# The left-over 18 rows of layer 0 made once for four groups instead of once for two, in a three-layer CIN tower on one core

## The chip, the cores and the metric

One core of one Trainium2 chip runs the whole program. The metric is device time of one execution in microseconds (us); lower is better.

## The reference, cut to what matters

1024 samples each look up 39 rows of 16 numbers (`e`, samples x fields x depth). Three layers of a compressed interaction network follow, then a small dense tower.

```python
B, F0, D = (512, 39, 16)          # the batch of the inputs is 1024
CIN = [128, 128, 128]
def _cin_layer(X0, Xi, W, b):     # Wr: 128 x 39 x Fi
    return jnp.einsum('hjk,bjd,bkd->bhd', Wr, X0, Xi) + b[None, :, None]
X0 = Xi = e
for W, b in Ws:
    Xi = _cin_layer(X0, Xi, W, b)
    res.append(Xi.sum(axis=2))
z = jnp.concatenate(res, axis=1)
h = jnp.maximum(jnp.concatenate([z, dense_ctx], axis=1) @ W_top1 + b_top1, 0.0)
h = jnp.maximum(h @ W_top2 + b_top2, 0.0)
y = h @ W_top3
```

Layer 0 has X0 on both sides, so it needs the products of the 39 fields by pairs, 780 of them. The kernel makes 768 rows of products (6 x 128) in one place and the pairs that are left in 18 rows more. These 18 rows are the "rest", and the change is about them.

## The kernel before, in words

A tile is 128 samples; there are 8 tiles. A tile has 16 groups of 8 samples (8 samples x depth 16 = 128 columns), and a quarter of a tile is 4 groups. The text calls the work of one group index i on every engine **body i**. Each engine's instructions stand in an order written out by hand, and semaphores tie them together.

What each engine does in body i:

- **TensorE (PE)**: ten chunks (`ORDER`, places c = 0 to 9), each three matmuls of up to 512 columns for layer 1. Five chunks go to ScalarE (`y_act`, two banks, group i) and five to VectorE (`y_dve`, three banks, group i-1). A bank is filled again only when its reader is through with it. Between chunks stand the seven matmuls of layer 0 for the next pair of groups (`layer0`, places c = 4, 6, 8 of an even body and c = 0 to 3 of an odd body), the last of which reads `z_rest`; one matmul of layer 2's first half (`g_matmul`); and in bodies 2 to 5 layer 2's second half and the dense tower of the tile before (`layer2`, 39 matmuls in body 2, `top1` in body 3, `top2` in body 4, `top3` in body 5).
- **ScalarE (ACT)**: scales its five chunks into `scaled`, four instructions each (`scale`, m = 0 to 4), and copies `g_ps` (`g_copy`). In an odd body it writes `x1_hi` after m = 2.
- **GpSimd (POOL)**: adds the five scaled chunks with four adds of 128 x 512 (line 415), with two or three gathers for the next tile between them in most bodies.
- **VectorE (DVE)**: 19 multiply-adds of 128 x 128 (line 693), one `products` of 128 x 768 (tile `z`, line 639) for the group four ahead, one reduction (`x2`, line 701), and in an odd body `x1_low` and `res0_sum`.

The rest is made in three steps, in this kernel for a pair of groups in each even body. `rest_products` (DVE, line 651) multiplies two 18 x 256 pieces of `x_lay` into `rest_z`. `z_high` (ACT, lines 466 and 467) rounds `rest_z` twice into `z_rest`. `z_low` (DVE, line 657) writes the difference of the two. Their places are: `rest_products` right behind `products`; `z_high` behind the scaling of chunk m = 2; `z_low` behind the multiply-adds of chunks 1 and 2. SyncE's `lay_out` of a quarter waits for the `products` and the `rest_products` of the quarter two before it.

Ahead of the loop, `first_fill` (PE) and `first_copy` (ACT and DVE) build the first quarter of `x_lay` from seven banks, and the first `products`, rest and layer 0 follow.

Of the kernel before, what the change touches and what calls it, by code (L numbers as in the profile page):

```python
# [121 lines left out]
def dlrm_cin_kernel(nc, tables, ids, dense_t, w0a, w0b, rest_a, rest_b, b0, w1_t, b1, w2_t, b2,  # L122
                    wt1, bt1, wt2, bt2, wt3, identity, spreads, row_mask, turned, out):
    ctx = ExitStack()
    with ctx:
# [36 lines left out]
        rest_z = sb("rest_z", [REST, PAIR * P])  # L162
        z_rest = sb("z_rest", [REST_ROWS, PAIR * P], F32R)
# [131 lines left out]
        def _(sp):  # L295
# [25 lines left out]
            def lay_out(t, q):  # L321
# [3 lines left out]
                wait(sp, s_rest_z, t, PPT, QG // PAIR * (q - 1))  # L325
# [122 lines left out]
        def _(act):  # L448
# [104 lines left out]
            def body(t, first, last):  # L553
                for i in range(GPT):
# [3 lines left out]
                    for m in range(AC):  # L558
# [3 lines left out]
                        if m == 2 and i % PAIR == 0 and not (last and i + PAIR >= GPT):  # L562
                            z_high(t, i // PAIR + 1)
# [53 lines left out]
        def _(dve):  # L617
# [26 lines left out]
            def rest_products(t, pair):  # L644

                i = PAIR * pair
                q = i // QG
# [1 line left out]
                wait(dve, s_zlo, t, PPT, pair - 1)
                both = slice(i % QG * P, (i % QG + PAIR) * P)  # L650
                nc.vector.tensor_tensor(rest_z[:, :], x_lay[0:REST, q % 2, NA + NB, both],  # L651
                                        x_lay[0:REST, q % 2, NA + NB + 1, both], ALU.mult).then_inc(s_rest_z, 1)

            def z_low(t, pair):

                wait(dve, s_zhi, t, PPT, pair + 1)
# [47 lines left out]
            def body(t, first, last):  # L704
                for i in range(GPT):
# [5 lines left out]
                    if i % PAIR == 0 and not (last and i + PAIR >= GPT):  # L711
                        rest_products(t, i // PAIR + 1)
# [5 lines left out]
                    if i % PAIR == 0 and not (last and i + PAIR >= GPT):  # L718
# [362 lines left out]
```

## Time and profile before

| what | value |
|---|---|
| median of 3 runs | 1395.46 us (1394.75 to 1395.92) |
| the profiled execution | 1397.94 us |
| its span, first to last instruction | 1396.0 us |
| tiles 1 to 6, each | 161.9 to 166.0 us |
| granted TensorE clock, mean | 0.994 |

The profiled execution is 1.9 us outside its span and 2.5 us above the median. A body is measured here from the end of one `x2` reduction on DVE to the end of the next; body 2 of tile 3 ends at 600.82 us, for example.

### The profile page before, as it was taken

The numbers are of one execution on the slowest core, as the hardware profiler recorded it, in microseconds if no ns is written. First come the engines' busy times: TensorE is split into PE (matmuls) and PEld (weight loads), VectorE is DVE, ScalarE is ACT, GpSimd is POOL, SyncE is SP. The second block draws the span as 40 slices with busy tenths as digits, with TensorE's granted clock in tenths as the row PEclk, the third lists the DMA queues.
The fourth block names the chain that finished last, engine by engine and source line by source line (L and its number), as shares of the span: only waits on it lengthen the run. The fifth ranks groups of instructions, "written<-read, shape, count | busy, mean of one in ns | idle before, by whom it ended". The sixth has DMA issues, their size and how long they took to land.

```text
span 1396.0 us, 23063 instructions
## 1 busy us (share of the span) xinstructions
PE 1305.9 (94%) x6196; PEld 1045.0 (75%) x6196; DVE 1195.7 (86%) x2981; ACT 887.3 (64%) x2984; POOL 1033.3 (74%) x850
## 2 busy tenths in 40 slices
PE   0689998999999999999999999999999999999998
PEld 0567776887778777887778877788778877788777
DVE  2269999699996999789997899969998799978994
ACT  1156766576675767566665667757675676756773
POOL 7778788678885788777886788867887678844652
PEclk9899999999999999999999999999999999999999
DMA  6121221122110311112111221113111121111000
GB/s 227 29 65 44 43 53 31 38 53 60 44 38 17 64 45 45 45 26 57 38 40 45 52 57 35 40 22 67 47 45 44 23 57 38 45 43 41 6 1 1
DMA packets 100718, 63.18 MB, mean 45 GB/s; under 512 B 71852, under 2 KB 78264, under 8 KB 99933
## 3 DMA queue, kind: packets, MB, share of 16 engines
q1 hardware_dynamic: 89900, 58.95, 16.0%
q0 software_dynamic: 10688, 2.76, 2.6%
q8 instruction: 50, 0.82, 0.3%
q14 instruction: 80, 0.66, 0.2%
HBM read 13.92 MB, written 2.24 MB: 12 GB/s over the span
## 4 chain that ended last, share of the span: by engine, by line
PE 45%; DVE 28%; POOL 11%; issue 8%; ACT 7%; DMA 0%; DVEq 0%; POOLq 0%; ACTq 0%
PE y_act L828 15%; PE y_dve L828 13%; DVE parts L693 12%; DVE z L639 7%; POOL parts L415 6%; PE cin L819 5%; PE misc L862 5%; ACT scaled L486 5%; DVE rest_z L651 5%; POOL emb_first L402 3%; PE g_ps L852 3%; POOL emb L402 2%; DVE x L701 2%; PE misc L873 1%; ACT g_sb L475 1%
## 5 line engine op out<-in xcount | busy, mean ns | idle before, releaser
L486 ACT ACTIVATE scaled<-y_act,x_bd 128x128 f32<-128x128 f32 x2560 | 721.5, 384 | 253.0 <-PE y_act L828 231.9
L693 DVE SCALAR_TENSOR_TENSOR parts<-y_dve,x_bd,parts 128x128 f32<-128x128 f32 x2432 | 667.0, 340 | 118.2 <-PE y_dve L828 104.7
L415 POOL TENSOR_TENSOR parts<-parts,scaled 128x512 f32<-128x512 f32 x384 | 543.6, 1416 | 204.7 <-ACT scaled L486 185.8
L828 PE MATMUL y_act<-w_hi,x_hi 128*128 128x512 f32 x640 | 327.3, 511 | 20.0 <-ACT scaled L486 11.1
L402 POOL DMA_INDIRECT emb<-in_tbl,ids_tile x295 | 286.4, 971 | 50.7 <-POOL parts L415 22.6
L828 PE MATMUL y_dve<-w_hi,x_hi 128*128 128x512 f32 (+1 forms) x640 | 269.2, 421 | 17.1 <-DVE parts L693 17.1
L828 PE MATMUL y_act<-w_hi,x_lo 128*128 128x512 f32 x640 | 253.1, 395 | 0.0
L828 PE MATMUL y_act<-w_lo,x_hi 128*128 128x512 f32 x640 | 253.0, 395 | 0.0
L828 PE MATMUL y_dve<-w_hi,x_lo 128*128 128x512 f32 (+1 forms) x640 | 244.1, 381 | 0.0
L828 PE MATMUL y_dve<-w_lo,x_hi 128*128 128x512 f32 (+1 forms) x640 | 243.8, 381 | 0.0
L819 PE MATMUL cin<-z,w 128*128 128x256 f32 x768 | 229.4, 382 | 0.0
L415 POOL TENSOR_TENSOR parts<-scaled 128x512 f32<-128x512 f32 x128 | 165.0, 1289 | 68.6 <-DVE x L701 39.6
L639 DVE TENSOR_TENSOR z<-x_lay 128x768 f32<-128x768 f32 x128 | 199.8, 1562 | 0.8 <-issue 0.7
L828 PEld LDWEIGHTS y_act<-w_hi,x_hi 128*128 128x128 f32 x640 | 120.8, 189 | 89.2 <-ACT scaled L486 34.7
L819 PEld LDWEIGHTS cin<-z,w 128*128 128x128 f32 x768 | 146.2, 191 | 33.0
L701 DVE TENSOR_REDUCE x<-parts 128x128 f32<-128x640 f32 x128 | 166.6, 1301 | 4.4
L828 PEld LDWEIGHTS y_dve<-w_hi,x_hi 128*128 128x128 f32 x640 | 120.5, 188 | 59.6 <-DVE parts L693 32.4
L828 PEld LDWEIGHTS y_act<-w_hi,x_lo 128*128 128x128 f32 x640 | 120.5, 188 | 27.9
L828 PEld LDWEIGHTS y_dve<-w_hi,x_lo 128*128 128x128 f32 x640 | 120.2, 188 | 21.9
L828 PEld LDWEIGHTS y_act<-w_lo,x_hi 128*128 128x128 f32 x640 | 121.6, 190 | 17.9
L828 PEld LDWEIGHTS y_dve<-w_lo,x_hi 128*128 128x128 f32 x640 | 120.9, 189 | 18.1
L466 ACT CAST z_rest<-rest_z 18x256 fp32r<-18x256 f32 x64 | 25.8, 402 | 168.9 <-DVE rest_z L651 168.9
(101 smaller groups left out, 939.5 us busy)
## 6 DMA issues: line engine op xcount, KB each, us to landing
x_lay<-x_f SPq DMA_DIRECT2D x465, 78.0 KB
emb<-in_tbl,ids_tile POOLq DMA_INDIRECT x295
x_diag<-x_bd SPq DMA_DIRECT2D x256, 9.8 KB
x_lay<-x_f SPq DMA_DIRECT2D x155, 22.0 KB
g_sb<-in_w_t SPq DMA_DIRECT2D x1, 2496.0 KB, 16.6
w<-in_w_t SPq DMA_DIRECT2D x1, 2496.0 KB, 22.3
x_lay<-x_f SPq DMA_DIRECT2D x62, 36.0 KB
turned<-emb SPq DMA_DIRECT2D x7, 312.0 KB, 5.2
```

The source lines that it names most:

```text
L402: nc.gpsimd.indirect_dma_start(out=to[:, f * D:(f + 1) * D], out_offset=None, in_=tables[f], in_offset=bass.IndirectOffsetOnAxis(ap=indice ...
L415: nc.gpsimd.tensor_tensor(out_, a, b, ALU.add).then_inc(s_pool, 1)
L466: nc.scalar.copy(z_rest[HI:HI + REST, :], rest_z[:, :])
L486: ins = nc.scalar.activation(to[:, k * H:(k + 1) * H], y_act[(AC * i + m) % ACT_BANKS][:, k * H:(k + 1) * H], ACT.Copy, scale=x_bd[:, i, j ...
L639: nc.vector.tensor_tensor(to[:, 0:KT, :].rearrange("r (m n) c -> r m n c", m=NA), lay[:, 0:NA, :].unsqueeze(2).broadcast_to([P, NA, NB, P] ...
L651: nc.vector.tensor_tensor(rest_z[:, :], x_lay[0:REST, q % 2, NA + NB, both], x_lay[0:REST, q % 2, NA + NB + 1, both], ALU.mult).then_inc(s ...
L693: nc.vector.scalar_tensor_tensor(out=acc, in0=bank[:, k * H:(k + 1) * H], scalar=x_bd[:, i, j:j + 1], in1=acc, op0=ALU.mult, op1=ALU.add). ...
L701: nc.vector.tensor_reduce(x2[:, i % 2, :], parts[:, first:first + JC + 1, :].rearrange("p s h -> p h s"), AX_X, ALU.add).then_inc(s_x2, 1)
L819: nc.tensor.matmul(cin0, w0[:, k, :], z[:, pair % 2, k, :], start=(k == 0), stop=False)
L828: ins = nc.tensor.matmul(bank[:, 0:hi - lo], x[:, i % 4 * P:(i % 4 + 1) * P], w[:, lo:hi], start=(p == 0), stop=(p == 2))
L852: nc.tensor.matmul(g_ps[:, 0:GB * FJ], x2[:, i % 2, :], x_diag[:, q % 2, i % QG, :, :], start=True, stop=True).then_inc(s_g, 1)
L862: ins = nc.tensor.matmul(misc[:, 0:P], w2[:, j, :], g_sb[:, j, :], start=(j == 0), stop=(j == F - 1))
```

## The change

`rest_z` and `z_rest` are 512 columns wide instead of 256. The three steps are made once for four groups, each on 18 x 512: `rest_products` in bodies 1, 5, 9, 13 behind `products`; `z_high` in the same bodies, behind the last scaling (m = 4); `z_low` in the body after, behind the multiply-adds of chunks 1 and 2. PE reads half of `z_rest` for each pair. At the start the seven fills are dealt out in another way (`FIRST_FILLS`): ACT copies five banks and DVE two, where they copied four and three.

```diff
-        rest_z = sb("rest_z", [REST, PAIR * P])
-        z_rest = sb("z_rest", [REST_ROWS, PAIR * P], F32R)
+        rest_z = sb("rest_z", [REST, QC])
+        z_rest = sb("z_rest", [REST_ROWS, QC], F32R)
...
-                wait(sp, s_rest_z, t, PPT, QG // PAIR * (q - 1))
+                wait(sp, s_rest_z, t, QUARTERS, q - 1)
...
-            def z_high(t, pair):
-
-                wait(act, s_rest_z, t, PPT, pair + 1)
-                wait(act, s_cin0, t, PPT, pair)
+            def z_high(t, q):
+
+                wait(act, s_rest_z, t, QUARTERS, q + 1)
+                wait(act, s_cin0, t, PPT, QG // PAIR * q)
...
-                        if m == 2 and i % PAIR == 0 and not (last and i + PAIR >= GPT):
-                            z_high(t, i // PAIR + 1)
+                        if m == 4 and i % QG == 1 and not (last and i + QG >= GPT):
+                            z_high(t, i // QG + 1)
...
-            def rest_products(t, pair):
-
-                i = PAIR * pair
-                q = i // QG
+            def rest_products(t, q):
+
                 wait(dve, s_lay[q % 2], t, 16 * LAYOUTS * QUARTERS // 2, 16 * LAYOUTS * (q // 2 + q % 2))
...
-                    if i % PAIR == 0 and not (last and i + PAIR >= GPT):
-                        rest_products(t, i // PAIR + 1)
+                    if i % QG == 1 and not (last and i + QG >= GPT):
+                        rest_products(t, i // QG + 1)
...
-                    if i % PAIR == 0 and not (last and i + PAIR >= GPT):
-                        z_low(t, i // PAIR + 1)
+                    if i % QG == 2 and not (last and i + QG >= GPT):
+                        z_low(t, i // QG + 1)
...
-                    wait(pe, s_zlo, t, PPT, pair + 1)
-                    nc.tensor.matmul(cin0, w0_rest[:, :], z_rest[:, :], start=False, stop=True).then_inc(s_cin0, 1)
+                    wait(pe, s_zlo, t, QUARTERS, pair * PAIR // QG + 1)
+                    c = pair * PAIR % QG * P
+                    nc.tensor.matmul(cin0, w0_rest[:, :], z_rest[:, c:c + PAIR * P], start=False, stop=True).then_inc(s_cin0, 1)
```

On VectorE, body 4 of the first tile and the beginning of body 5, before (`parts` are the multiply-adds, `x<-parts` the reduction that ends a body):

```order
L693 SCALAR_TENSOR_TENSOR parts<-y_dve,x_bd,parts 128x128 x4
L639 TENSOR_TENSOR z<-x_lay 128x6x128
L651 TENSOR_TENSOR rest_z<-x_lay 18x256
L693 SCALAR_TENSOR_TENSOR parts<-y_dve,x_bd,parts 128x128 x8
L657 TENSOR_TENSOR z_rest<-rest_z,z_rest 18x256
L693 SCALAR_TENSOR_TENSOR parts<-y_dve,x_bd,parts 128x128 x7
L701 TENSOR_REDUCE x<-parts 128x128
L693 SCALAR_TENSOR_TENSOR parts<-y_dve,x_bd,parts 128x128 x4
L639 TENSOR_TENSOR z<-x_lay 128x6x128
L693 SCALAR_TENSOR_TENSOR parts<-y_dve,x_bd,parts 128x128 x8
L676 SCALAR_TENSOR_TENSOR x_lo<-cin,b_sb,x_hi 128x256
L668 TENSOR_REDUCE res<-cin 128x16
```

The same engine in the changed kernel, bodies 4 and 5 of the first tile:

```order
L689 SCALAR_TENSOR_TENSOR parts<-y_dve,x_bd,parts 128x128 x4
L638 TENSOR_TENSOR z<-x_lay 128x6x128
L689 SCALAR_TENSOR_TENSOR parts<-y_dve,x_bd,parts 128x128 x15
L697 TENSOR_REDUCE x<-parts 128x128
L689 SCALAR_TENSOR_TENSOR parts<-y_dve,x_bd,parts 128x128 x4
L638 TENSOR_TENSOR z<-x_lay 128x6x128
L647 TENSOR_TENSOR rest_z<-x_lay 18x512
L689 SCALAR_TENSOR_TENSOR parts<-y_dve,x_bd,parts 128x128 x8
L672 SCALAR_TENSOR_TENSOR x_lo<-cin,b_sb,x_hi 128x256
L664 TENSOR_REDUCE res<-cin 128x16
L689 SCALAR_TENSOR_TENSOR parts<-y_dve,x_bd,parts 128x128 x7
L697 TENSOR_REDUCE x<-parts 128x128
```

Body 4 has lost both small instructions, and body 5 has one of 18 x 512 behind `z`. The difference (`z_rest`) stands alone in body 6.

On ScalarE, from body 4 on in the first tile, before (`scaled` x4 is one chunk):

```order
L466 CAST z_rest<-rest_z 18x256
L467 CAST z_rest<-rest_z 18x256
L486 ACTIVATE scaled<-y_act,x_bd 128x128 x4
L475 COPY g_sb<-g_ps 128x8x40
L486 ACTIVATE scaled<-y_act,x_bd 128x128 x16
L460 ACTIVATE x_hi<-cin,b_sb 128x256
L486 ACTIVATE scaled<-y_act,x_bd 128x128 x4
L475 COPY g_sb<-g_ps 128x8x40
L486 ACTIVATE scaled<-y_act,x_bd 128x128 x16
```

The same stretch in the changed kernel, from the copy of `g_ps` in body 4 on:

```order
L475 COPY g_sb<-g_ps 128x8x40
L486 ACTIVATE scaled<-y_act,x_bd 128x128 x16
L460 ACTIVATE x_hi<-cin,b_sb 128x256
L486 ACTIVATE scaled<-y_act,x_bd 128x128 x4
L475 COPY g_sb<-g_ps 128x8x40
L486 ACTIVATE scaled<-y_act,x_bd 128x128 x4
L466 CAST z_rest<-rest_z 18x512
L467 CAST z_rest<-rest_z 18x512
L486 ACTIVATE scaled<-y_act,x_bd 128x128 x16
```

The two casts are gone from the middle of the even body and stand behind the last chunk of the odd body 5, before the first chunk of body 6.

## Rows read from the trace of the kernel before

**Rows 1.** The page: busy time, share of the span and instructions of each engine

```profile
PE 1305.9 (94%) x6196; PEld 1045.0 (75%) x6196; DVE 1195.7 (86%) x2981; ACT 887.3 (64%) x2984; POOL 1033.3 (74%) x850
```

**Rows 2.** Stretches (bodies 4, 12, 13 of tile 3): us, PE, PEld, DVE, ACT, POOL busy

```profile
612.74:623.94 11.20, 11.20 (x60) 9.59 (x58) 11.04 (x24) 8.07 (x28) 8.09 (x7) 1.00 0.17 41
...
691.03:700.81 9.78, 9.48 (x43) 7.35 (x41) 9.68 (x24) 6.93 (x24) 7.92 (x7) 1.00 0.17 42
700.81:709.65 8.84, 8.84 (x40) 7.04 (x39) 8.56 (x24) 6.60 (x23) 7.72 (x8) 1.00 0.34 89
```

**Rows 3.** Groups of DVE, 623.94 to 747.51 us (body 5 to the next tile's body 1)

```profile
L693 DVE SCALAR_TENSOR_TENSOR parts<-y_dve,x_bd,parts 128x128 f32<-128x128 f32 x247 | 67.6, 339 | 3.3 <-PE y_dve L828 2.5 <-POOL parts L415 0.6
L639 DVE TENSOR_TENSOR z<-x_lay 128x768 f32<-128x768 f32 x13 | 21.2, 1628 | 0.0
...
L651 DVE TENSOR_TENSOR rest_z<-x_lay 18x256 f32<-18x256 f32 x6 | 9.0, 1501 | 0.0
L657 DVE TENSOR_TENSOR z_rest<-rest_z,z_rest 18x256 fp32r<-18x256 f32 x6 | 3.6, 608 | 0.2
```

**Rows 4.** Timeline of DVE in an even body (body 12 of tile 3)

```profile
691.99 1.61 DVE L639 TENSOR_TENSOR z<-x_lay 128x768 f32<-128x768 f32 x1
693.52 1.50 DVE L651 TENSOR_TENSOR rest_z<-x_lay 18x256 f32<-18x256 f32 x1
...
697.12 0.42 DVE L657 TENSOR_TENSOR z_rest<-rest_z,z_rest 18x256 fp32r<-18x256 f32 x1
```

**Rows 5.** Timeline of POOL in the same body

```profile
692.91 1.83 POOL L415 TENSOR_TENSOR parts<-parts,scaled 128x512 f32<-128x512 f32 x1
...
697.12 2.98 POOL L415 TENSOR_TENSOR parts<-parts,scaled 128x512 f32<-128x512 f32 x2 [1.26 <-ACT scaled L486]
```

**Rows 6.** Timeline of ACT: the cast in the same body, the last chunk of body 13

```profile
695.05 0.41 ACT L466 CAST z_rest<-rest_z 18x256 fp32r<-18x256 f32 x1 [2.72 <-DVE rest_z L651]
...
705.47 1.17 ACT L486 ACTIVATE scaled<-y_act,x_bd 128x128 f32<-128x128 f32 x4
```

**Rows 7.** Instructions by line over the run: ns min/median/max

```profile
L651 DVE TENSOR_TENSOR rest_z<-x_lay x64: 405/1499/1514, 65.1 to 1341.9; 18x256 f32<-18x256 f32 x64
...
L639 DVE TENSOR_TENSOR z<-x_lay x128: 940/1558/2119, 65.4 to 1333.1; 128x768 f32<-128x768 f32 x128
...
L415 POOL TENSOR_TENSOR parts<-parts,scaled x384: 1270/1300/1843, 81.6 to 1370.2; 128x512 f32<-128x512 f32 x192
```

**Rows 8.** Stretches of rest_z alone (DVE, ACT): bodies 4 and 6 of tile 3

```profile
612.74:623.94 11.20, 2.88 (x2) 0.81 (x2) 1.00 0.17 41
...
633.43:643.94 10.51, 3.07 (x2) 0.81 (x2) 1.00 0.37 53
```

**Rows 9.** Groups of DVE before the loop, 50 to 86 us, POOL making no adds

```profile
L639 DVE TENSOR_TENSOR z<-x_lay 128x768 f32<-128x768 f32 x5 | 4.6, 950 | 0.8 <-issue 0.7
...
L651 DVE TENSOR_TENSOR rest_z<-x_lay 18x256 f32<-18x256 f32 x2 | 0.8, 409 | 0.1
```

**Rows 10.** Groups of DVE in tile 0, 95.91 to 255.34 us

```profile
L639 DVE TENSOR_TENSOR z<-x_lay 128x768 f32<-128x768 f32 x16 | 29.9, 1870 | 0.0
...
L651 DVE TENSOR_TENSOR rest_z<-x_lay 18x256 f32<-18x256 f32 x8 | 12.0, 1501 | 0.0
L657 DVE TENSOR_TENSOR z_rest<-rest_z,z_rest 18x256 fp32r<-18x256 f32 x8 | 5.6, 701 | 0.3
```

**Rows 11.** The chain that ended last, in a stretch without waits of PE

```profile
616.16 0.54 PE g_ps L852 x2
616.69 0.70 PE y_act L828 x3
...
618.08 0.43 PE cin L819 x2
...
620.33 0.52 PE y_dve L828 x3
```

**Rows 12.** Timeline of PE before the loop

```profile
75.19 0.47 PE L822 MATMUL cin<-z_rest,w_rest 82*128 82x256 f32 x1
```

More of the change, by code:

```diff
@@ L267, in first_parts @@
         def first_parts(m):
-            if m == 3:
-                return [(LAYS - 1, 0), (LAYS - 1, 1)]
-            return [(m % 4 * 2 + k, m // 4) for k in range(2)]
+            return FIRST_FILLS[m]
         def first_copy(copy, m, written):
-            if m == 3:
-                copy(x_lay[:, 0, LAYS - 1, :], first_banks[m][:, :]).then_inc(written, 1)
+            (lay, half), (other, _) = first_parts(m)
+            if lay == other:
+                copy(x_lay[:, 0, lay, :], first_banks[m][:, :]).then_inc(written, 1)
             else:
-                lay, half = first_parts(m)[0]
                 cols = slice(half * PAIR * P, (half + 1) * PAIR * P)
@@ L642, in products, with z_low @@
                                         ALU.mult).then_inc(s_z, 1)
-            def rest_products(t, pair):
-                i = PAIR * pair
-                q = i // QG
+            def rest_products(t, q):
                 wait(dve, s_lay[q % 2], t, 16 * LAYOUTS * QUARTERS // 2, 16 * LAYOUTS * (q // 2 + q % 2))
[L649 to L656, printed above, removed]
+                wait(dve, s_zlo, t, QUARTERS, q)
+                nc.vector.tensor_tensor(rest_z[:, :], x_lay[0:REST, q % 2, NA + NB, :],
+                                        x_lay[0:REST, q % 2, NA + NB + 1, :], ALU.mult).then_inc(s_rest_z, 1)
+            def z_low(t, q):
+                wait(dve, s_zhi, t, QUARTERS, q + 1)
                 nc.vector.tensor_tensor(z_rest[LO:LO + REST, :], rest_z[:, :],
@@ L754, in _ @@
             wrap()
-            for i in range(0, ZLEAD, PAIR):
-                for m in (1, 3) if i == 0 else (5,):
-                    dve.wait_ge(s_spread, m + 1)
-                    first_copy(nc.vector.tensor_copy, m, s_first_dve)
-                dve.wait_ge(s_first_act, 2 if i == 0 else 4)
-                dve.wait_ge(s_first_dve, 2 if i == 0 else 3)
-                if i == 0:
-                    rest_products(0, 0)
-                products(0, i)
-                products(0, i + 1)
-                if i == 0:
-                    z_low(0, 0)
-                    for half in range(2):
-                        x_bd_first(half)
-                else:
-                    x1_low(0, 0)
-                    res0_sum(0, 0)
+            for m in (1, 3):
+                dve.wait_ge(s_spread, m + 1)
+                first_copy(nc.vector.tensor_copy, m, s_first_dve)
+            dve.wait_ge(s_first_act, 2)
+            dve.wait_ge(s_first_dve, 1)
+            products(0, 0)
+            products(0, 1)
+            dve.wait_ge(s_first_act, 3)
+            dve.wait_ge(s_first_dve, 2)
+            rest_products(0, 0)
+            for half in range(2):
+                x_bd_first(half)
+            z_low(0, 0)
+            dve.wait_ge(s_first_act, 5)
+            products(0, 2)
+            products(0, 3)
+            x1_low(0, 0)
+            res0_sum(0, 0)
             dve.wait_ge(s_bias, 2)
@@ L990, in _ @@
                 layer0(0, 0, k)
[L992 to L993 removed]
+            pe.wait_ge(s_first_act, 5)
+            pe.wait_ge(s_first_dve, 2)
             pe.wait_ge(s_xbd, 2)
```

9 lines of the change are left out of this document (4 added, 5 removed).

## The prediction

> **What bounds the kernel now.** First the page [rows 1]: PE is busy 94% of the span, DVE 86%, POOL 74%, ACT 64%. That alone would make PE the bound, but a busy PE is also one that is fed late, so I went on to the stretches of single bodies [rows 2]. An even body such as 12 takes 9.78 us and DVE is busy for 9.68 of them; the odd body 13 takes 8.84 with DVE busy for 8.56. PE's own need can be summed from a stretch of the chain without a wait [rows 11]: five chunks of 0.70, four of 0.70, one of 0.52, 0.54 for `g_ps` and three layer 0 matmuls of 0.43, together 8.65 us a body. So odd bodies run close to PE's pace, and even bodies run about 1 us above it, at DVE's. In bodies 2, 3 and 4 PE has the dense work of the tile before on top. In body 4 this is eight short matmuls, and still DVE is busy for 11.04 of 11.20 us [rows 2]. I take bodies 4 to 15, 0 and 1 as DVE's, and 2 and 3 as PE's.
>
> What DVE spends there stands in the groups of a 123.6 us stretch of thirteen bodies [rows 3]: six `rest_z` at 1501 ns, six `z_rest` at 608 ns, thirteen `z` at 1628 ns, and about 3.5 us idle. The small ones are far dearer than their size. Before the loop, where POOL adds nothing, `rest_z` takes 409 ns and `z` 950 ns [rows 9]; in the loop the median `rest_z` takes 1499 ns and the longest 1514 [rows 7]. The timelines show why. `z` runs from 691.99 to about 693.5 [rows 4]. A POOL add issued at 692.91 takes 1.83 us where the median add takes 1.30 [rows 7], so it stood until `z` was done and ended at 694.74 [rows 5]. `rest_z`, issued at 693.52 [rows 4], then ends at 695.02, which is 0.28 us after that add: it had waited for POOL. The third step meets POOL too. In body 12 it wins a dead heat at 697.12 and takes 0.42 us while the add beside it is held up [rows 4, 5]; in body 6 it loses, and the two small instructions cost 3.07 us together [rows 8], that is 1.57 for the third step.
>
> The Trainium skill, page "SBUF — State Buffer", section "Who interferes with whom", says that a DVE instruction with two SBUF inputs contends with a GpSimd instruction that reads SBUF, and that the one issued second is blocked for the whole of the first. By that rule a 512-column step would wait exactly as long as a 256-column one, and the trace agrees as far as it goes: the waits above end with the add and do not scale with the columns.
>
> A second cost is on ACT. In order behind chunk m = 2 it waits for `rest_z`: 2.72 us in body 12 [rows 6]. Meanwhile chunk m = 3 is not scaled, POOL's next add waits 1.26 us for it [rows 5], and PE is idle in even bodies only: 9.48 busy of 9.78, against all of 8.84 in the odd one [rows 2].
>
> **The change, part by part.** *One small step on DVE.* No row shows 18 x 512. From the unblocked rows, 409 ns for 256 columns and 950 for 768, a column costs 1.06 ns, so 512 columns cost 0.27 us more than 256: 0.68 us free [rows 9]. The Trainium skill, page "VectorE: DVE Perf Modes", section "The TRN2 errata — SBUF-src ops pay a fixed extra latency per instruction", gives (N+151)/0.96 for an fp32 `tensor_tensor`, an estimate of 0.69 us here; the sum would differ by less than 1 us over the run.
>
> `rest_products` stays right behind `z`, where it nearly always finds an add in its way, so I take 1.50 + 0.27 = 1.77 us; its bounds are 0.68 (never blocked) and 1.79 (from the maximum of 1.514) [rows 7]. `z_low` moves to another body, away from the dead heat with POOL. I take today's mean plus the columns, 0.61 + 0.27 = 0.88; the bounds are 0.68 and 1.57 + 0.27 = 1.84 [rows 3, 8].
>
> *The stretch of thirteen bodies* (5 to 15, 0, 1). Out: 9.0 + 3.6 = 12.6 us [rows 3]. In: four `rest_z` (bodies 5, 9, 13, 1) 7.1 and three `z_rest` (6, 10, 14) 2.6, together 9.7. DVE gains 2.9. The fourth `z_rest`, in body 2, lies in PE's stretch and is covered by DVE's waits for PE there; without that cover it would cost 0.88 a tile.
>
> *Body 4* loses both steps, 2.88 us [rows 8]. PE needs 8.65 and eight matmuls of half the columns of a layer 0 matmul for `top2`, an estimate of 0.22 each, 10.4 us; so only 0.8 of the 2.88 is gained before PE takes over.
>
> *ACT's casts.* Two of 0.41 us for two groups become two for four [rows 6]. One costs between 0.41 (nothing for the columns) and 0.82 (twice); I take 0.6. ACT is busy for about 7 us of 9 to 10 [rows 2], so its own time hides. What counts is the place. In an odd body the last chunk's scaling runs from 705.47 to 706.64 [rows 6], while DVE's body began at 700.81 [rows 2]; four multiply-adds of 67.6 / 247 = 0.27 and a `z` of 1.63 bring it to 703.5 [rows 3], so a `rest_z` of 1.77 behind them would be done by about 705.3. The wait of 2.7 us on ACT should be gone, and with it most of POOL's 1.26 and PE's gap. Behind the casts stand the four scalings of the next body's m = 0, delayed by about 1.2 us; PE can go on for two chunks meanwhile. I value the freed order at 1.0 us a tile, out of the 3.5 us for which DVE is idle in the stretch; the bounds are 0 and 2.5, what DVE there waits for PE [rows 3].
>
> *SyncE.* Of the two waits of `lay_out` the one on `rest_products` is now met earlier, so the layout of a quarter is released one body sooner, behind `products`. DVE never waits for a layout in the loop, so this costs and brings nothing.
>
> *The start.* PE runs without a gap from the first fill to the rest's matmul at 75.19 [rows 12]. The new deal delays `z_low` to about 72.2 (last copy, two casts of 0.6, one step of 0.68), 3 us early. I cost it at nothing; if that cover failed, it would be the part above 3 us, once.
>
> *Sum.* Tiles 1 to 6: 2.9 + 0.8 + 1.0 = 4.7 each, 28 us. Tile 0 has no dense work before it: 12.0 + 5.6 = 17.6 us out [rows 10], 4 x 1.77 + 4 x 0.97 = 11.0 in (its `z_rest` average 0.70 today), 6.6, of which I take 5.5, as its gathers are denser and POOL is nearer. Tile 7 makes no rest for groups after its last, so its share is smaller: 3.5 us, an estimate from 4.7 by its ten bodies of this kind instead of fourteen. Together 37 us. The profiled execution was 1397.94 us, so it becomes 1361; the median lies 2.5 below it, so I predict **1359 us**.
>
> **The rivals.** *DVE is freed more than that.* If `rest_z` and `z_low` find POOL out of the way, the steps cost 0.68 each: 4.8 us in, not 9.7, so a tile gains 7.8 + 0.8, six tiles 52, tile 0 12, tile 7 4: 1395.5 - 68 = 1327. PE's 8.65 a body allows that. Against it: behind `z` an add has always been queued in DVE's bodies [rows 7]. A half of it, 1343, is the likely form. Chance 0.14.
>
> *New dead heats.* `z_low` meets an add every time: 1.84 instead of 0.88, and no freed order. Then a tile gains 0.8 alone, tile 0 17.6 - 14.5 = 3.1, tile 7 about 2: 10 us, 1385. Today the mean of 0.61 between 0.42 and 1.57 says that about one in six is blocked that way [rows 3, 8]. Chance of something between this and the forecast, 1372 to 1390: 0.22.
>
> *`z` is blocked more (the other side).* `z` takes 0.95 us free and up to 2.12 [rows 7, 9]; its mean of 1628 ns [rows 3] depends on when POOL's adds come, and these move with ACT. If all thirteen `z` of a stretch are hit as the worst are, at 2.1, that is 0.47 x 13 = 6.1 us against a gain of 4.7: six tiles 8 us slower, tile 0 and 7 back to nothing: 1404. It decides from a mean `z` of 1628 + 4700 / 13 = 1990 ns on. For it: `z` already averages 1870 in tile 0 [rows 10]. A longer step also holds POOL up longer, by the 0.27 us of its columns, on up to eight adds a tile. The Trainium skill's page "SBUF — State Buffer", section "Who interferes with whom", has the block last for the whole of the instruction that came first, whichever engine it is on; by that rule the 0.27 is paid in full. Chance 0.08.
>
> *The gain is off the path.* DVE's time is saved, but ACT or POOL hold the pace: within 3 us of before. Against it: DVE is busy for 97% of those bodies, POOL for 7.9 of 9.8 [rows 2]. Chance 0.04.
>
> **How the numbers follow.** The forecast itself (1350 to 1372) has 0.52. A difference of 0.2% is about what a measurement of this kernel can tell from none. Faster: 0.14 + 0.22 + 0.52 = 0.88; same 0.04; slower 0.08. The range leaves out the far ends of the first rival and the slower cases: 1341 to 1388.
>
> **What would show it.** Right: `rest_z` 32 times at about 1.77 us, `z_rest` at 0.7 to 1.1, ACT's wait for `rest_z`, 2.72 us in body 12 now, below 0.5 in most bodies, bodies with i % 4 = 1 the longest at 10 to 10.5 us and those with i % 4 = 0 near 8.7. Wrong: a mean `z` over 1.8 us, ACT's wait merely moved, or even bodies as long as before.

## The result: 1377.25 us, half of the forecast gain

| kernel | median of the runs | span of the profiled execution | its own time |
|---|---|---|---|
| before | 1395.11 us (1393.57 to 1395.92, 4 runs) | 1396.0 | 1397.94 |
| changed | 1377.25 us (1376.87 to 1378.63, 4 runs) | 1375.1 | 1376.87 |

The ratio is 0.9875, 95% interval 0.9858 to 0.9892. The changed kernel is 17.9 us faster. It was predicted at 1359 us, 36 us faster, with a range of 1341 to 1388.

From the end of the first `x2` reduction to that of the last, with a tile counted up to the end of the next tile's body 0, the time divides like this (before, changed): tile 0 149.4 and 141.3 us; tiles 1 to 6, 163.79 and 161.13 each; tile 7 150.9 and 151.3. The first `x2` ends at 97.22 us instead of 95.91, and behind the last one stand 18.5 us instead of 17.1. So tile 0 gave 8.1 us, the six full tiles 16.0, and 3.1 were lost at the two ends and in tile 7. The sum is the 20.9 us between the two spans. The 1.4 us at the tail need not be the change's doing: they go with a lower granted clock, which two executions of another kernel of this case have and have not (last section).

The profile after, first its page: span, busy times, then the chain that ended last.

```profile
span 1375.1 us, 22872 instructions
...
PE 1292.0 (94%) x6196; PEld 1055.5 (77%) x6196; DVE 1145.5 (83%) x2916; ACT 890.4 (65%) x2921; POOL 1034.8 (75%) x850
...
PE 77%; DVE 11%; POOL 6%; issue 3%; ACT 2%; DMA 0%; DVEq 0%; POOLq 0%; ACTq 0%
```

DVE has lost 50 us of work [rows 1] and the kernel 21 us of span. The chain now runs on PE for 77%, where it was 45% before, and on DVE for 11% instead of 28%.

The groups of DVE in the stretch that answers to [rows 3], 612.13 to 733.90 us, again thirteen bodies (busy, mean ns of one, idle before and its releasers):

```profile
L689 DVE SCALAR_TENSOR_TENSOR parts<-y_dve,x_bd,parts 128x128 f32<-128x128 f32 x247 | 67.1, 337 | 5.0 <-PE y_dve L825 4.8
L638 DVE TENSOR_TENSOR z<-x_lay 128x768 f32<-128x768 f32 x13 | 19.4, 1496 | 0.0
...
L647 DVE TENSOR_TENSOR rest_z<-x_lay 18x512 f32<-18x512 f32 x4 | 6.0, 1506 | 0.0
L653 DVE TENSOR_TENSOR z_rest<-rest_z,z_rest 18x512 fp32r<-18x512 f32 x3 | 5.2, 1717 | 0.1
```

The rest costs DVE 11.2 us here where it cost 12.6 [rows 3], with seven steps instead of twelve. `z` fell from 1628 to 1496 ns, and DVE waits 4.8 us for PE where it waited 2.5. The stretch itself is 121.8 us long instead of 123.6.

Bodies 2, 4, 12, 13 and 14 of the same tile, in the view of [rows 2]:

```profile
572.99:590.07 17.08, 17.08 (x107) 15.29 (x106) 8.65 (x23) 7.91 (x27) 8.29 (x7) 1.00 0.02 2
601.70:612.13 10.43, 10.43 (x55) 8.94 (x54) 8.33 (x22) 6.81 (x24) 7.77 (x7) 1.00 0.27 71
677.98:686.34 8.36, 8.36 (x39) 6.99 (x38) 8.32 (x22) 5.89 (x21) 7.71 (x7) 1.00 0.32 87
686.34:697.03 10.69, 9.98 (x43) 7.45 (x42) 10.09 (x25) 8.20 (x28) 9.21 (x8) 1.00 0.18 37
697.03:706.59 9.56, 9.56 (x44) 7.90 (x44) 9.46 (x24) 6.39 (x22) 7.87 (x6) 1.00 0.04 3
```

Body 4 went from 11.20 to 10.43 us, the forecast 0.8. Body 12 is 1.4 us shorter, but body 13, which took 8.84 [rows 2], takes 10.69, and PE is idle in it for 0.7 us.

Now the waits. Of the kernel before, ScalarE's own (us in total, times, longest):

```profile
ACT scaled L486 <- PE y_act L828: 231.9, 230, 4.7
ACT z_rest L466 <- DVE rest_z L651: 168.9, 56, 4.8
```

The same view of the changed kernel, over all engines:

```profile
ACT scaled L486 <- PE y_act L825: 373.8, 335, 4.7
POOL parts L415 <- ACT scaled L486: 170.1, 143, 4.5
DVE parts L689 <- PE y_dve L825: 134.9, 134, 3.6
...
PEld y_act L825 <- DVE x_lo L672: 21.1, 27, 1.0
...
PE y_act L825 <- DVE x_lo L672: 13.9, 21, 1.2
```

DVE's wait for PE grew from 104.7 to 134.9 us. Of the 169 us in which ScalarE stood for `rest_z`, 1.1 are left. In their place it waits for PE, its source of work. POOL's wait for ScalarE, 202.6 us before, fell to 170.1. One of PE's own waits grew: the one for `x_lo`, which `x1_low` writes. It was 5.3 us in 12 waits (and 9.8 of its weight loads) and is 13.9 in 21 (21.1). The chain shows where it comes from, in body 9 of tile 3 (start, us, what):

```profile
649.18 0.71 PE y_dve L825 x3
...
651.04 1.43 DVE z L638
652.47 1.70 DVE rest_z L647
654.17 0.32 DVE parts L689 x2
...
656.24 0.40 DVE x_lo L672
656.64 0.04 issue
656.68 1.66 PE y_act L825 x6
```

In an odd body `x1_low` stands behind `z`, `rest_z` and eight multiply-adds, and PE's next chunk of layer 1 reads what it writes. `rest_z` has moved from bodies without an `x1_low` into bodies with one, right in front of it.

### The profile page after: what moved, and what is told of

Its sections match the earlier page's. It is cut to its first block, busy times and chain, and to the rows that moved or that the text cites. A ratio compares the mean times of both kernels' runs of the same rounds, so it can differ in the third digit from the quotient of the medians.

```text
span 1375.1 us, 22872 instructions
## 1 busy us (share of the span) xinstructions
PE 1292.0 (94%) x6196; PEld 1055.5 (77%) x6196; DVE 1145.5 (83%) x2916; ACT 890.4 (65%) x2921; POOL 1034.8 (75%) x850
## 4 chain that ended last, share of the span: by engine, by line
PE 77%; DVE 11%; POOL 6%; issue 3%; ACT 2%; DMA 0%; DVEq 0%; POOLq 0%; ACTq 0%
PE y_act L825 28%; PE y_dve L825 24%; PE cin L815 11%; PE misc L859 5%; DVE parts L689 5%; PE g_ps L849 4%; DVE z L638 3%; POOL emb_first L402 3%; DVE rest_z L647 3%; POOL parts L415 2%; ACT scaled L486 2%; PE misc L870 1%; POOL emb L402 1%; PE misc L880 1%; PE misc L795 1%
## 5 line engine op out<-in xcount | busy, mean ns | idle before, releaser
L689 DVE SCALAR_TENSOR_TENSOR parts<-y_dve,x_bd,parts 128x128 f32<-128x128 f32 x2432 | 663.6, 338 | 150.2 <-PE y_dve L825 134.9
L825 PE MATMUL y_act<-w_hi,x_hi 128*128 128x512 f32 x640 | 329.0, 514 | 19.0 <-DVE x_lo L672 13.9
L402 POOL DMA_INDIRECT emb<-in_tbl,ids_tile x295 | 292.3, 991 | 51.2 <-POOL parts L415 21.0
L825 PE MATMUL y_dve<-w_hi,x_hi 128*128 128x512 f32 (+1 forms) x640 | 273.9, 428 | 13.0 <-DVE parts L689 11.9
L638 DVE TENSOR_TENSOR z<-x_lay 128x768 f32<-128x768 f32 x128 | 188.6, 1475 | 0.8 <-issue 0.8
L825 PEld LDWEIGHTS y_act<-w_hi,x_hi 128*128 128x128 f32 x640 | 121.1, 189 | 64.9 <-DVE x_lo L672 21.1
L475 ACT COPY g_sb<-g_ps 128x320 f32<-128x320 f32 x128 | 96.7, 756 | 8.9 <-PE g_ps L849 8.9
```

Of the source, the lines that this page charges most:

```text
L402: nc.gpsimd.indirect_dma_start(out=to[:, f * D:(f + 1) * D], out_offset=None, in_=tables[f], in_offset=bass.IndirectOffsetOnAxis(ap=indice ...
L475: nc.scalar.copy(g_sb[:, :, GB * i:GB * i + GB].rearrange("k j b -> k b j"), g_ps[:, 0:GB * FJ].rearrange("k (b j) -> k b j", b=GB)).then_ ...
L638: nc.vector.tensor_tensor(to[:, 0:KT, :].rearrange("r (m n) c -> r m n c", m=NA), lay[:, 0:NA, :].unsqueeze(2).broadcast_to([P, NA, NB, P] ...
L689: nc.vector.scalar_tensor_tensor(out=acc, in0=bank[:, k * H:(k + 1) * H], scalar=x_bd[:, i, j:j + 1], in1=acc, op0=ALU.mult, op1=ALU.add). ...
L825: ins = nc.tensor.matmul(bank[:, 0:hi - lo], x[:, i % 4 * P:(i % 4 + 1) * P], w[:, lo:hi], start=(p == 0), stop=(p == 2))
```

## The experiments

Twelve runs were made in three batches on three chips, with 5 to 12 executions each; h1, h2 and h3 repeat the changed kernel, e4 and e8, so they are nine new kernels. Inside a batch the kernel before was run too, and its own median differs more than that of any other kernel: 1401.95 (1398.21 to 1405.04), 1393.26 (1391.53 to 1399.24) and 1398.89 us (1391.12 to 1403.09), while the changed kernel gave 1377.25 and 1376.83. The ratios are to the kernel before of the same batch. The last three columns are times between `x2` reductions in the profile.

| label | median us (lowest to highest) | ratio, 95% interval | tile 0 | tiles 1 to 6, each | tile 7 |
|---|---|---|---|---|---|
| e1_rest_z_body0 | 1369.17 (1367.77 to 1370.70) | 0.9766 [0.9750, 0.9782] | 141.7 | 160.25 | 150.4 |
| e2_rest_z_behind_x1_low | 1362.90 (1362.70 to 1364.31) | 0.9724 [0.9709, 0.9739] | 139.4 | 159.15 | 151.3 |
| e3_z_low_twice | 1399.36 (1397.61 to 1402.63) | 0.9985 [0.9975, 0.9995] | 142.4 | 164.67 | 151.3 |
| e4_before_z_high_later | 1363.58 (1363.14 to 1364.92) | 0.9727 [0.9712, 0.9743] | 141.2 | 159.61 | 148.7 |
| e5_e2_z_low_behind_chunk3 | 1362.26 (1361.63 to 1363.91) | 0.9782 [0.9768, 0.9795] | 138.5 | 159.08 | 151.2 |
| e6_no_rest_steps | 1354.34 (1352.97 to 1354.57) | 0.9717 [0.9704, 0.9731] | 135.9 | 158.16 | 152.0 |
| e7_z_high_behind_chunk2 | 1395.00 (1392.79 to 1397.62) | 1.0009 [1.0000, 1.0018] | 144.4 | 163.91 | 150.7 |
| e8_rest_z_body0_behind_chunk2 | 1361.16 (1359.93 to 1362.55) | 0.9769 [0.9756, 0.9782] | 140.5 | 159.03 | 150.7 |
| h1_changed_again | 1376.83 (1376.38 to 1378.03) | 0.9855 [0.9825, 0.9885] | 140.9 | 161.16 | 151.3 |
| h2_before_casts_behind_chunk3 | 1363.50 (1363.25 to 1364.56) | 0.9760 [0.9730, 0.9790] | 141.3 | 159.6 | 148.7 |
| h3_changed_both_moved | 1360.92 (1360.16 to 1361.50) | 0.9740 [0.9710, 0.9769] | 140.5 | 159.04 | 150.6 |
| h4_before_casts_behind_chunk4 | 1387.75 (1385.03 to 1388.72) | 0.9930 [0.9902, 0.9958] | 141.6 | 162.96 | 151.9 |

### First batch: where the missing half went

**e1.** `rest_products` goes into bodies 0, 4, 8, 12, where no `x1_low` stands.

```diff
-                    if i % QG == 1 and not (last and i + QG >= GPT):
+                    if i % QG == 0 and not (last and i + QG >= GPT):
                         rest_products(t, i // QG + 1)
```

> The changed kernel with rest_products moved one body earlier, from bodies 1, 5, 9, 13 to bodies 0, 4, 8, 12 (which have no x1_low); everything else as changed. Theory A (x1_low, for which PE's first chunk of the next pair waits, stands behind rest_z on VectorE; PE loses about 1 us each of 30 times): 1348 to 1356, the wait of PE for x_lo falls from 35 us to under 12. Rival B (VectorE's sum over four bodies is the bound, wherever the step stands): within 4 us of 1377. Rival C (the blocked z_rest of 2.0 us is what costs): within 6 us of 1377 unless z_rest gets shorter too.

It came out 8 us below the changed kernel. PE's waits for `x_lo` fell from 13.9 us in 21 to 1.8 in 2 (with those of its weight loads, from 35.0 to 5.5). `rest_z` still takes 1.77 us, but nothing that PE needs soon stands behind it. The wait went as theory A said, but the time missed its range of 1348 to 1356 by 13 us: the 30 us less of such waits were worth 8. The two rivals, within 4 or 6 us of 1377, are out as well.

**e2.** It stays in its bodies and stands behind `x1_low`; the casts go behind chunk m = 1 of the next body, so that they don't wait for it.

```diff
-                        if m == 4 and i % QG == 1 and not (last and i + QG >= GPT):
+                        if m == 1 and i % QG == 2 and not (last and i + QG >= GPT):
                             z_high(t, i // QG + 1)
...
-                    if i % QG == 1 and not (last and i + QG >= GPT):
-                        rest_products(t, i // QG + 1)
...
                         x1_low(t, (i + 1) // PAIR)
+                    if i % QG == 1 and not (last and i + QG >= GPT):
+                        rest_products(t, i // QG + 1)
```

> The changed kernel with rest_products in the same bodies (1, 5, 9, 13) but behind x1_low instead of behind products, and z_high two chunks later (behind m = 1 of the next body) so that ScalarE doesn't stand still for it. Theory A: x1_low is early again and the loss is gone, 1350 to 1360. Rival B: 1374 to 1380, since VectorE does the same work in the same body. If ScalarE or z_low stall instead (z_low comes 3 chunks after z_high), 1365 to 1375 with a new wait of VectorE for z_high.

It is 14.3 us below the changed kernel, by both the medians and the spans, and 3 above the range of theory A. Two places were changed here, `rest_products` and the casts; e1 is the cleaner test of the first. Bodies 2, 9 and 10 of its tile 3, same columns as above:

```profile
566.47:581.89 15.42, 15.42 (x94) 13.70 (x93) 8.66 (x22) 7.91 (x26) 8.29 (x7) 1.00 0.02 3
...
641.01:651.69 10.68, 9.70 (x43) 7.62 (x43) 9.86 (x26) 8.34 (x28) 9.31 (x8) 1.00 0.26 70
651.69:661.24 9.55, 9.55 (x44) 7.76 (x43) 9.45 (x24) 5.96 (x20) 7.86 (x6) 1.00 0.08 11
```

Body 2 fell from 17.08 to 15.42 us. There PE's dense work follows, and all of its lateness counts: in the changed kernel the chain in body 1 is the same as above, `z` 1.87, `rest_z` 1.70, `x_lo`. Bodies 9 and 10 did not move (10.69 and 9.55 before the edit), so the edit pays once a tile, around body 2, and not three times, which I had not expected. In body 9 DVE is busy for 0.3 us less than before the edit and the body is as long.

**e3.** One more difference of the same kind, into a tile that nobody reads, right ahead of `z_low`.

```diff
+                wait(dve, s_spare, t, QUARTERS, q)
+                nc.vector.tensor_tensor(spare[LO:LO + REST, :], rest_z[:, :],
+                                        z_rest[HI:HI + REST, :].bitcast(F32), ALU.subtract).then_inc(s_spare, 1)
                 nc.vector.tensor_tensor(z_rest[LO:LO + REST, :], rest_z[:, :],
```

> The changed kernel with z_low made twice in its body (once into a spare tile): 32 more steps of 18 x 512 on VectorE, 0.7 to 2.0 us each, 22 to 64 us of work. Theory A (VectorE has slack in bodies 2, 6, 10, 14, PE sets the pace there): at most 8 us slower than 1377. Rivals B and C (VectorE's sum, or the blocked z_rest, is the bound): 20 us or more slower.

Body 10 of its tile, timeline of DVE:

```profile
505.65 1.21 DVE L640 TENSOR_TENSOR z<-x_lay 128x768 f32<-128x768 f32 x1
506.79 2.15 DVE L694 SCALAR_TENSOR_TENSOR parts<-y_dve,x_bd,parts 128x128 f32<-128x128 f32 x8
508.96 2.02 DVE L656 TENSOR_TENSOR spare<-rest_z,z_rest 18x512 fp32r<-18x512 f32 x1
510.91 1.76 DVE L658 TENSOR_TENSOR z_rest<-rest_z,z_rest 18x512 fp32r<-18x512 f32 x1
```

Both are blocked, and the body grows from 9.55 to 11.24 us: 1.69 for a step of 1.76. In bodies 10 and 14 DVE has no slack. Over the run 32 more steps of 1.54 us on average are 49 us of work, and 22 us are lost: a step that is added costs what it takes in bodies 10 and 14, and less elsewhere.

**e4.** The kernel before, with one number changed: the casts one chunk later. VectorE is untouched and still makes both steps for every pair.

```diff
-                        if m == 2 and i % PAIR == 0 and not (last and i + PAIR >= GPT):
+                        if m == 3 and i % PAIR == 0 and not (last and i + PAIR >= GPT):
                             z_high(t, i // PAIR + 1)
```

> The kernel before with z_high one chunk later on ScalarE (behind m = 3 instead of m = 2), still once for two groups: ScalarE's wait for rest_z (169 us) should mostly go, VectorE's work stays. If the freed order on ScalarE is a part of the gain, 1385 to 1391; if VectorE's work alone set the even bodies, within 3 us of 1395.

1363.58 us: below the changed kernel by 14, within the range of e2, and 21 us below the 1385 to 1391 that I had put even for the case that the freed order counts. The waits that it changed:

```profile
POOL parts L415 <- ACT scaled L486: 152.8, 131, 4.5
...
ACT z_rest L466 <- DVE rest_z L651: 50.2, 48, 2.4
```

118 us less wait on ScalarE gave 34 us of span, and POOL's wait for ScalarE fell from 202.6 to 152.8 us with it. This run decides most of the question.

### Second batch: the wait put back, and the floor

**e7.** The changed kernel with its casts behind chunk m = 2, of the body in which `rest_z` is made. VectorE keeps its halved steps; ScalarE's wait is back.

```diff
-                        if m == 4 and i % QG == 1 and not (last and i + QG >= GPT):
+                        if m == 2 and i % QG == 1 and not (last and i + QG >= GPT):
                             z_high(t, i // QG + 1)
```

> The changed kernel with z_high put back behind the scaling of chunk m = 2 (in bodies 1, 5, 9, 13), so that ScalarE waits for rest_z in the middle of a body again, in one body of four instead of one of two; VectorE as changed. Theory F (ScalarE's wait for rest_z was what the kernel before paid, 34 us of span by the run with z_high one chunk later): about half of that comes back as a loss, ratio 0.996 to 1.002. If VectorE's work is all that counts: 0.986 to 0.989, as the changed kernel.

The whole gain is gone, as theory F expected: 1395.00 us, ratio 1.0009. POOL's wait for ScalarE is back at 202.7 us. Bodies 9 and 10 of tile 3 show how 48 us of wait on ScalarE, in 31 pieces, become 18 us of the kernel. ScalarE in body 9, then POOL, then DVE:

```profile
664.96 0.62 ACT L466 CAST z_rest<-rest_z 18x512 fp32r<-18x512 f32 x1 [1.64 <-DVE rest_z L647]
665.60 0.62 ACT L467 CAST z_rest<-rest_z 18x512 fp32r<-18x512 f32 x1
666.24 1.14 ACT L486 ACTIVATE scaled<-y_act,x_bd 128x128 f32<-128x128 f32 x4
```

```profile
667.46 1.28 POOL L415 TENSOR_TENSOR parts<-parts,scaled 128x512 f32<-128x512 f32 x1 [1.69 <-ACT scaled L486]
...
669.87 1.31 POOL L415 TENSOR_TENSOR parts<-parts,scaled 128x512 f32<-128x512 f32 x1
...
672.31 1.28 POOL L415 TENSOR_TENSOR parts<-scaled 128x512 f32<-128x512 f32 x1
```

```profile
671.28 1.12 DVE L689 SCALAR_TENSOR_TENSOR parts<-y_dve,x_bd,parts 128x128 f32<-128x128 f32 x4 [0.39 <-POOL parts L415]
672.32 2.10 DVE L638 TENSOR_TENSOR z<-x_lay 128x768 f32<-128x768 f32 x1
```

The casts wait 1.64 us, POOL's next add 1.69, and POOL is late for the rest of the body. Then DVE waits 0.39 for POOL's `parts`, and its next `z` is issued 0.01 us behind an add of POOL and takes 2.10 us. In the changed kernel the same `z` takes 1.23 (issued at 661.05, in front of an add at 661.61, which then took 1.81). 0.39 and 0.87 are 1.26 of the 1.37 us by which body 10 is longer (10.92 for 9.55).

**e6.** Both DVE steps are left out of the loop (one element is cleared instead, so that all waits stay). The casts stay.

```diff
-                nc.vector.tensor_tensor(rest_z[:, :], x_lay[0:REST, q % 2, NA + NB, :],
-                                        x_lay[0:REST, q % 2, NA + NB + 1, :], ALU.mult).then_inc(s_rest_z, 1)
...
+                else:
+                    nc.vector.memset(spare[0:1, 0:1], 0.0).then_inc(s_rest_z, 1)
...
```

> The changed kernel without rest_products and z_low in the loop (a memset of one element keeps each semaphore; the rest of the first quarter is used for all, so a part of layer 0 is left out). Gives what VectorE's two steps cost in the changed kernel, about 12.4 us of VectorE a tile. Theory D: 6 to 10 us a tile come back until PE's floor (about 152 to 155 us a tile), ratio 0.93 to 0.955. Theory E: the floor is reached already, ratio above 0.968.

DVE is busy for 79% and a tile takes 158.16 us. This is tile 3's window, whole:

```profile
549.62:707.71 158.09, 157.00 (x763) 129.50 (x762) 130.29 (x360) 110.17 (x365) 123.51 (x104) 1.00 0.20 46
```

PE is busy for 157.00 of 158.09 us, so with the other engines' order as it is, hardly more can come from DVE: with no rest at all on it, a tile gains 5.6 us against before, and e2, e4 and e8 already have 4.2 to 4.8 of them. That is theory E, and D's 6 to 10 us a tile are not there. My forecast of 4.7 a tile was nearly all that there was.

**e5.** e2, with the difference one chunk later, between chunks 3 and 4.

```diff
-                    if i % QG == 2 and not (last and i + QG >= GPT):
-                        z_low(t, i // QG + 1)
...
+                    if i % QG == 2 and not (last and i + QG >= GPT):
+                        z_low(t, i // QG + 1)
+                    if before:
```

> The kernel with rest_products behind x1_low and z_high two chunks later (ratio 0.972 to before), and in addition z_low one chunk later on VectorE (between the multiply-adds of chunks 3 and 4 instead of between 2 and 3), away from the POOL add that it always meets. Theory D (in bodies 5 to 1 VectorE's own cycles plus its waits for POOL adds set the pace): z_rest falls from 2.02 us to below 1.5 in bodies 10 and 14 and the time follows by up to 1.3 us each, ratio 0.958 to 0.968. Theory E (PE's floor is reached at 0.972): within 0.002 of 0.972.

`z_rest` takes 0.68 us in bodies 10 and 14 instead of 2.02, and the tile stays at 159.1. A part of the block came back in other steps (in most tiles `z` in body 9 takes 1.95 to 1.99 us instead of about 1.5 and `rest_z` 1.75 instead of 1.35, and the difference in body 2 takes 1.81 instead of 1.20). The rest became idle time: DVE is busy for 1.8 us less in tile 3, which is as long as in e2. So the theory that the blocked difference by itself costs the missing gain falls: what e3 adds in these bodies is paid, what e5 takes away is not given back. Their ratios differ only because the kernel before differs between the two batches.

**e8.** `rest_products` in bodies 0, 4, 8, 12 behind chunk 2, and the difference between chunks 3 and 4 of body 2, 6, 10, 14.

```diff
-                    if i % QG == 1 and not (last and i + QG >= GPT):
-                        rest_products(t, i // QG + 1)
...
+                    if i % QG == 0 and not (last and i + QG >= GPT):
+                        rest_products(t, i // QG + 1)
...
```

> The changed kernel with rest_products in bodies 0, 4, 8, 12 and behind the multiply-adds of chunk 2 instead of right behind products, and z_low between chunks 3 and 4 of the body after next. Both small steps leave the places where an add of POOL stands in their way. Theory D: rest_z at 0.7 to 1.3 us instead of 1.77, ratio 0.955 to 0.968. If an add is met there as well, 0.970 to 0.978.

The best of all complete kernels, at 1361.16 us, 16 below the changed one. But `rest_z` did not come free as theory D wanted: its median is 2.13 us, more than the 1.77 of the changed kernel, and the ratio of 0.977 is that of the other case, an add met there as well. So the fastest kernel has the most strongly blocked `rest_z` of all: where nothing urgent stands behind it, its length is not what sets the time.

### Third batch: the four side by side on one chip

> The changed kernel as it is, once more, so that the next three can be compared with it on one chip. Every theory expects what was measured: about 18 us below the kernel before (ratio 0.985 to 0.989, 1374 to 1379 us).

> The kernel before with its casts one chunk later (z_high behind m = 3), once more. If ScalarE's wait explains the whole gain, this is 10 to 18 us faster than the changed kernel on the same chip (1359 to 1367), although VectorE still makes both small steps for every pair. The theory that VectorE's saved steps bring the gain expects it to be slower than the changed kernel.

> The changed kernel with rest_z made in bodies 0, 4, 8, 12 behind chunk 2 and the difference between chunks 3 and 4, once more. If what VectorE's halved steps bring is nothing once ScalarE does not wait and TensorE is fed, it equals the kernel before with later casts within 3 us (1358 to 1364). If the halved steps still bring their 50 us of VectorE time partly, it is over 5 us faster than that one.

h2 is e4 and h3 is e8. Both came out as expected if ScalarE's wait explains the gain. On one chip the changed kernel takes 1376.83, the kernel before with later casts 1363.50, and the changed kernel with both steps moved 1360.92 us. No two of these ranges touch. The one-number edit beats the changed kernel by 13.3 us, with VectorE doing twice the number of small steps. The 2.6 us (0.2%) between the last two are all that the halved steps bring on top in the best place found for them, and of the 2.2 us between the two profiled spans 1.3 lie behind the last `x2`, where the granted clock differed. A full tile takes 159.59 us in h2 and 159.04 in h3.

DVE's groups in h2, in its own stretch of body 5 to the next body 1 (604.40 to 724.35 us), say why it is so little:

```profile
L639 DVE TENSOR_TENSOR z<-x_lay 128x768 f32<-128x768 f32 x13 | 19.5, 1496 | 0.0
...
L651 DVE TENSOR_TENSOR rest_z<-x_lay 18x256 f32<-18x256 f32 x6 | 9.0, 1502 | 0.0
...
L657 DVE TENSOR_TENSOR z_rest<-rest_z,z_rest 18x256 fp32r<-18x256 f32 x6 | 2.5, 418 | 0.2
```

With the casts later, the six differences cost 418 ns each instead of 608 [rows 3], and `z` falls to 1496 ns, exactly as in the changed kernel. The rest costs DVE 11.5 us here, in twelve steps; in the changed kernel 11.2, in seven. What looked like a gain of wide steps is the gain of casts that don't hold ScalarE up. That it passes through POOL is read from its waits and from the timeline of e7; no run delayed POOL alone.

**h4.** The same edit one step further: the casts behind chunk m = 4 in the kernel before.

```diff
-                        if m == 2 and i % PAIR == 0 and not (last and i + PAIR >= GPT):
+                        if m == 4 and i % PAIR == 0 and not (last and i + PAIR >= GPT):
```

> The kernel before with its casts two chunks later (z_high behind m = 4 in the same even bodies). ScalarE then waits for rest_z nowhere; but VectorE's z_low, behind chunks 1 and 2, would have to wait for the casts. If only ScalarE's wait matters, this is as fast as the casts behind m = 3 (1360 to 1366). If the wait then merely goes over to VectorE (casts at about 6.5 us of a body of 9.5, z_low wanted at about 6), VectorE loses 1 to 3 us in each even body: 1390 to 1480.

1387.75 us, 24 slower than one chunk earlier. DVE's waits:

```profile
DVE parts L693 <- PE y_dve L828: 76.9, 62, 3.5
DVE z_rest L657 <- ACT z_rest L467: 36.7, 24, 6.0
```

ScalarE's wait for `rest_z` is down to 3.0 us in 2 pieces; DVE waits for the casts instead, 36.7 us in 24 waits. It came out below the 1390 to 1480 that I had put for this case, because only 24 of the 64 differences wait. With one pair of casts for each pair of groups, only one of the three places that were tried is right.

## Why the prediction was wrong, step by step

The direction and most durations held. The sum did not: 17.9 us instead of 36. **The step that failed is the one that turned VectorE's saved time into time of the tile**: 2.9 us for the stretch of thirteen bodies and 0.8 for body 4, on the ground that all these bodies are DVE's. The tiles of four runs split what a full tile gained:

| from, to | what differs | tiles 1 to 6, each |
|---|---|---|
| before, e4 | the casts one chunk later, nothing on DVE | 163.79 to 159.61, 4.2 gained |
| e4, e2 | the wide steps, and `rest_z` behind `x1_low` | 159.61 to 159.15, 0.5 gained |
| e2, changed | `rest_z` in front of `x1_low`, the casts at m = 4 | 159.15 to 161.13, 2.0 lost |

So the 3.7 us that I took for DVE were worth about 0.5 once ScalarE did not wait, 2.0 us of loss stand in no term of my sum, and the freed order, which I put at 1.0, was worth 4.2. The last error hides a part of the other two. The 1377 measured lies inside my range of 1341 to 1388 by that luck. It also lies inside 1372 to 1390, the range of the rival that I called new dead heats; that rival had no gain from the freed order at all, so its number is no confirmation of it either.

- **The freed order, 1.0 us a tile: sized four times too low.** I took it out of DVE's 3.5 idle us and gave it an upper bound of 2.5. e4, which does nothing else, gives 4.2 us a tile, 8.2 in tile 0 and 2.2 in tile 7, and 34 us less span in all; e7, which takes it back in the changed kernel, costs 2.8 us a tile and all that the change had brought. My error was to look for its worth in DVE's idle time. It isn't there. When POOL's adds are late, DVE's own instructions grow: `z` 1628 against 1496 ns, the difference 608 against 418. Those I had booked as fixed durations of "before". The number that should have warned me was ScalarE's total of 168.9 us in 56 waits, of which I had read one, 2.72 us in body 12 [rows 6].
- **Out 12.6, in 9.7 on DVE.** Out was right. In was 11.2. `rest_z` came at 1.77 us in bodies 1, 9 and 13 as forecast, and at 0.67 in body 5. `z_rest` was put at 0.88 and came at a mean of 1.72 in this stretch, with 2.02 or 2.03 in bodies 10 and 14 (1.53 over the run). That is above my upper bound of 1.84, and the rival of new dead heats, the likeliest of those I rejected, was right on this part. The forecast 2.9 us of DVE's work shrank to 1.4 by it. e5 and e8 show that this size is not what cost the time.
- **The place of `rest_z`.** I said that it stays right behind `z`, which is so, and never named what is queued behind it in an odd body: `x1_low`, for which PE's next chunk waits. The chain now shows it. Out of its way the kernel is 14.3 us faster in e2, which moves the casts too, and 8 in e1. It is the part of the gain that the change did not keep.
- **Body 4, 0.8 us.** 0.77 measured, from 11.20 to 10.43 us. But e4, in which DVE keeps both steps there, has it at 10.76 already: more than half of the gain came with the casts.
- **ACT's casts, 0.6 us each, and the wait gone.** 0.602 and 0.617 us, and of ScalarE's wait for `rest_z` 1.1 us in 2 pieces is left over the whole run.
- **PE's pace.** I took 8.65 us a body. That counts the three layer 0 matmuls of an even body; an odd one has four, so the mean is 8.87 by my own rows [rows 11]. In e6 bodies 8 to 15, 0 and 1 take 8.94 on average, before 9.53. PE stood closer behind DVE than I had it: e6 needs 158.2 us a tile, so beyond e4's 159.6 only 1.5 us are left for anything that DVE saves. This ends the rival "DVE is freed more", 1327: with the steps gone altogether the kernel takes 1354.
- **Tile 0 and tile 7.** 5.5 forecast and 8.1 measured; 3.5 forecast and -0.4 measured. Tile 7 takes 150 to 152 us in nearly all kernels, 152.0 even in e6, so what DVE does there is off the path. e4's 148.7 is the only one that moved it; why isn't shown.
- **The start, at nothing.** The first `x2` ends 1.3 us later. It is body 1, which now holds a `rest_z` of 1.75 us. The fills themselves were covered as said.
- **`z` blocked more, the other side.** Its mean fell, to 1475 ns over the run. e7, though, shows this rival at work: a little lateness of POOL makes `z` cost 2.10 in place of 1.23.

The predicted places of the long and short bodies came out in the main: of those with i % 4 = 1, bodies 9 and 13 take 10.7 us and body 1 takes 11.2, above the 10 to 10.5 that I gave, while body 5 takes 10.2; bodies 8, 12 and 0 are at 8.0 to 8.4. What stays open: why bodies 9 and 10 don't gain in e2, and what DVE's blocks would be with POOL's work placed on purpose; no order of POOL was tried.

## What to carry to other kernels

When a change both shortens work on one engine and moves a wait on another, look at the wait first, by its total over the run and not by one body: here 118 us less waiting on an engine that was busy 64% of the time brought 34 us, and halving the small steps on one that was busy 86% brought some 3 us more. The total says where to try and is no price: it went down further in h4, and the kernel got slower. Try the move alone, a single number here, before the rewrite. And for each instruction that is moved or widened, write down what stands behind it on its engine and which engine waits for that.

## What the runs showed of the hardware

- **Who was issued first did not decide every time.** In the changed kernel a difference of 18 x 512, free at 683 ns, was issued 0.18 us in front of an add of POOL, while POOL was still at a gather. DVE, then POOL:

```profile
662.20 2.15 DVE L689 SCALAR_TENSOR_TENSOR parts<-y_dve,x_bd,parts 128x128 f32<-128x128 f32 x8
664.38 2.03 DVE L653 TENSOR_TENSOR z_rest<-rest_z,z_rest 18x512 fp32r<-18x512 f32 x1
```

```profile
663.58 0.96 POOL L402 DMA_INDIRECT emb<-in_tbl,ids_tile  x1 [0.16 <-POOL parts L415]
664.56 2.99 POOL L415 TENSOR_TENSOR parts<-parts,scaled 128x512 f32<-128x512 f32 x2
```

  It took 2.03 us: it stood until the add was done at 665.85, and then took 0.55 more. The changed kernel's trace has 14 such differences, issued 0.16 to 0.18 us in front of an add while a gather ran, and all take 2.01 to 2.04 us. Ten `rest_z` were issued 0.02 to 0.18 us in front of an add with no gather running, and all take 0.67. A gather alone does not block either: with no add behind it within 0.65 us, such steps take 0.67 to 0.71 us (12 of them in e3). In e8, 20 `rest_z` issued 0.3 us in front of an add during a gather take 2.12 to 2.15. So a step loses to an add that is queued behind a running gather, even where the profile has the step start first; why is not shown. The Trainium skill, page "SBUF — State Buffer", section "Who interferes with whom", has the issue order decide who is blocked, and by the issue times of these traces that does not hold here. Where the add was running already, its rule that the block lasts for the whole of the other instruction agrees with the runs: a blocked step of 512 columns takes 1.77 us where one of 256 took 1.50, so it pays the rest of the add and then its own columns.
- **A free step of 18 x 512** took 671 to 683 ns, the 0.68 worked out from two other widths.
- **The clock at the end.** Behind the last `x2` the changed kernel's profiled execution was granted a mean of 0.90, that is for a part of it the lower of the two levels, 1.2 GHz, where before shows a mean of 1.00, the upper level of 2.4 GHz. The last 78 matmuls of layer 2 took 10.4 us instead of 9.0, which is the 1.4 us lost at the tail. In both PE had stood for 2.0 us for the last `x2`. It need not be a property of the kernel: e8 and h3 are the same program, and the stretch took 18.3 us at a mean of 0.91 in one and 17.1 us at 1.00 in the other. The stretches from just before the end of the last `x2`, before and then changed:

```profile
1378.60:1396.00 17.40, 14.61 (x120) 13.51 (x120) 0.34 (x1) 3.38 (x10) 0.00 (x0) 1.00 0.00 1
```

```profile
1356.20:1375.10 18.90, 16.01 (x120) 14.88 (x120) 0.39 (x1) 3.38 (x10) 0.00 (x0) 0.90 0.00 1
```

- **The kernel before scatters most**, 1391 to 1405 us over its executions, where most others keep within 3 us of their median. e3 and e7 come next and spread over some 5 us. These three also ran more often (11 to 17 times in a batch, the others 5 or 6). That near-simultaneous issues on DVE and POOL fall one way or the other is a guess; it was not tested.
